# Causal attention between two feed-forward blocks: scoring four diagonal blocks under one mask, and moving less by transfer

**Profile.** One profiled execution on the slowest core, in us unless ns is written; L12 is line 12 of the kernel. 1 busy time (PEld: TensorE's weight loads), 2 busy tenths in 40 slices (PEclk: granted clock), 3 DMA queues, 4 the chain that ended last, 5 costly groups with the idle time before them and its releaser, 6 DMA issues. The chain is left out here.

```text
span 1291.0 us, 22970 instructions
## 1 busy us (share of the span) xinstructions
PE 1170.9 (91%) x7984; PEld 842.5 (65%) x7984; DVE 779.9 (60%) x1269; ACT 592.6 (46%) x1201; POOL 461.4 (36%) x789
## 2 busy tenths in 40 slices
PE   5899999999995789999999999999868999999998
PEld 4778877887884544544444454544326888888887
DVE  6567667667655857777777776777413354544341
ACT  3332333333331057766667765766644332333322
POOL 2464564564554012222222211222134435544432
PEclk9999999999997559999999987999868999999999
DMA  5013313303306322222222222222031110222100
GB/s 183 4 55 139 115 49 130 129 33 130 130 34 200 127 72 72 78 78 76 76 76 76 77 76 75 76 77 77 12 88 40 61 52 32 65 65 65 32 17 17
DMA packets 87158, 99.01 MB, mean 77 GB/s; under 512 B 17949, under 2 KB 53533, under 8 KB 87082
## 3 DMA queue, kind: packets, MB, share of 16 engines
q1 hardware_dynamic: 87082, 98.02, 24.7%
HBM read 59.43 MB, written 38.01 MB: 75 GB/s over the span
## 5 line engine op out<-in xcount | busy, mean ns | idle before, releaser
L579 DVE TENSOR_REDUCE part_max<-ps 128x2 f32<-128x1024 f32 (+3 forms) x384 | 352.6, 954 | 117.5 <-PE ps L562 84.6
L1075 ACT ACTIVATE prob<-ps 128x512 f32<-128x512 f32 (+3 forms) x768 | 335.2, 490 | 166.4 <-PE ps L1033 159.0
L1115 POOL TENSOR_SCALAR_AFFINE_SELECT prob<-prob 128x256 f32<-128x256 f32 x256 | 104.0, 406 | 436.5 <-ACT prob L1075 436.5
L268 POOL TENSOR_TENSOR hl<-hid,hh 128x512 fp32r<-128x512 f32 x128 | 167.2, 1316 | 224.1 <-ACT hh L222 223.2
L184 PE MATMUL ps<-xh,w_h 128*128 128x512 f32 x512 | 206.3, 403 | 12.4 <-DVE hid L246 8.7
L1033 PE MATMUL ps<-qst,kst 49*128 49x512 f32 (+3 forms) x768 | 180.0, 465 | 38.1 <-ACT prob L1075 31.8
L185 PE MATMUL ps<-xl,w_h 128*128 128x512 f32 x512 | 204.8, 400 | 0.0
L1033 PEld LDWEIGHTS ps<-qst,kst 49*128 49x128 f32 x768 | 77.8, 198 | 194.2 <-ACT prob L1075 167.9
L186 PE MATMUL ps<-xh,w_l 128*128 128x512 f32 x512 | 204.4, 399 | 0.0
L1048 PE MATMUL ps<-prob,vq 128*32 128x512 f32 (+3 forms) x1536 | 182.1, 560 | 0.0
L215 ACT ACTIVATE silu<-ps 128x512 f32<-128x512 f32 x128 | 76.6, 599 | 206.3 <-PE ps L186 200.1
(11 more groups left out here) (101 smaller groups left out, 1462.4 us busy)
## 6 DMA issues: line engine op xcount, KB each, us to landing
qst<-qk_scratch SPq DMA_DIRECT2D x192, 64.0 KB, 2.5
kst<-qk_scratch SPq DMA_DIRECT2D x192, 64.0 KB
qk_scratch<-rope_h SPq DMA_DIRECT2D x32, 256.0 KB, 2.1
qk_scratch<-rope_l SPq DMA_DIRECT2D x32, 256.0 KB, 2.0
v_scratch<-vaug SPq DMA_DIRECT2D x8, 1024.0 KB, 4.6
vq<-v_scratch SPq DMA_DIRECT2D x16, 512.0 KB, 4.1
xin<-x SPq DMA_DIRECT2D x8, 512.0 KB, 4.2
x_scratch<-xo SPq DMA_DIRECT2D x8, 512.0 KB, 3.2
```

The source lines that it names most:

```text
L268: pool.tensor_tensor(f.hl[:, ht, :], f.hid[:, r, :], f.hh[:, ht, :].bitcast(F32), ALU.subtract)\
L579: dve.tensor_reduce(part_max[:, g, i:i + NB + 1:NB, t0 // CH], ps[:, bank:bank + 2, 0:keys], AX.X, ALU.max).then_inc(max_ready, 1)
L1075: act.activation(prob[:, step % PROBS, 2 * g + hh, 0:w], ps[:, KEYED + at % 3, 0:w], ACT.Exp, scale=SCALE).then_inc(prob_ready, 1)
```

**Old kernel.**

| what | value |
|---|---|
| time, median of 3 executions | 1293.63 us (1291.83 to 1302.76) |
| the profiled execution: time, span | 1292.74 us, 1291.0 us |
| TensorE, VectorE, ScalarE, GpSimd busy, share of the span | 91%, 60%, 46%, 36% |
| mean granted TensorE clock | 0.932 of full speed |
| first-pass reductions on VectorE (384) | 352.6 us |
| exponentials on ScalarE (768) | 335.2 us |
| evacuations of the output bank, two per quad: start of the first and of the last | 471.3 us, 942.7 us |
| transfers: packets, bytes | 87158, 99.01 MB |

**Reference program.**

```python
x = x + 0.5 * ffn(layernorm(x))      # silu(x W1) * (x W3), Walsh-Hadamard over 1024, W2
x = x + attention(layernorm(x))
x = x + 0.5 * ffn(layernorm(x))

def attention(x):
    q, k, v = x @ Wq + bq, x @ Wk + bk, x @ Wv + bv     # 16 heads of 16
    q, k = rope(q), rope(k)
    scores = q @ k.T / sqrt(16)                          # causal, 1024 x 1024 per head
    return softmax(scores) @ v @ Wo + bo
```

**Patch.** The first pass of a pair of heads now has ten units in place of twelve pieces. Two units each hold the four diagonal blocks of 128 keys of one half of the sequence side by side in a bank; their mask is added by one set of four matmuls per unit, two over all 512 columns and two over the 256 columns that can be non-zero. The rest of the rows is scored without a mask, two short blocks sharing a unit where they fit. The maxima are kept in three slots per row in place of two. ORDER is written anew, with the banks of each step in it, and every step waits for the last use of its banks; 28 items run ahead of the attention stage in place of 30. The three banks of the keyed scores are used in turn, 4 and 5, 6 and 4, 5 and 6; in the last quad 2, 3 and 4, 5.

The scratch memory in DRAM is laid out so that a quad is loaded by 16 transfers of Q and K in place of 24, its output is stored by one transfer per half in place of four, and its sums are read back from there by one transfer in place of eight. The reciprocals come at the twentieth keyed step of the next quad in place of the tenth and are stored by two transfers in place of one. The layout of the loads of the output projection follows.

```diff
@@ -40,7 +40,7 @@
 QUADS = B * NH // 4
 NB = S // P
 NEG = -1e38
-NPIECE = 12
+NPIECE = 10
 SCALE = float(DH) ** -0.5
...
@@ -62,11 +62,11 @@
         dve_passed, pool_passed = sem("dve_passed"), sem("pool_passed")
 
 
-        qk_d = nc.dram_tensor("qk_scratch", [2, 2, NC, D, CH], F32, kind="Internal").ap()
+        qk_d = nc.dram_tensor("qk_scratch", [2, NC, NH, 2, DH, CH], F32, kind="Internal").ap()
         v_d = nc.dram_tensor("v_scratch", [TOK, NH * 32], F32, kind="Internal").ap()
         x1_d = nc.dram_tensor("x1_scratch", [TOK, D], F32, kind="Internal").ap()
-        att_d = nc.dram_tensor("att_scratch", [NC, D, CH], F32, kind="Internal").ap()
-        rec_d = nc.dram_tensor("rec_scratch", [QUADS, 4, S], F32, kind="Internal").ap()
+        att_d = nc.dram_tensor("att_scratch", [QUADS * 2, P, CH], F32, kind="Internal").ap()
+        rec_d = nc.dram_tensor("rec_scratch", [2 * QUADS, 4, CH], F32, kind="Internal").ap()
 
         ones_d = nc.dram_tensor("ones_scratch", [1, S], F32, kind="Internal").ap()
...
@@ -82,7 +82,7 @@
         sums, rec = sb("sums", [P, 32]), sb("rec", [P, 32])
         causal_raw, causal_r = sb("causal_raw", [P, 2, 2, P]), sb("causal_r", [P, 2, 2, P], F32R)
         ones = sb("ones", [1, S])
-        part_max, row_max = sb("part_max", [P, 2, 2 * NB, 2]), sb("row_max", [P, 2, 2 * NB])
+        part_max, row_max = sb("part_max", [P, 2, 3, 2 * NB]), sb("row_max", [P, 2, 2 * NB])
         negmax = sb("negmax", [2 * NB, 2, P], F32R)
         ps = ctx.enter_context(nc.psum_tensor("ps", [P, 8, CH], F32))
         GATE, LIN, YB, TB = (0, 1), (2, 3), 4, 6
...
@@ -333,12 +333,16 @@
         score_ready, max_ready, row_max_ready, part_set = sem("score_ready"), sem("max_ready"), sem("row_max_ready"), sem("part_set")
         negmax_loaded = [sem(f"negmax_loaded{r}") for r in range(2)]
         keyed_ready, prob_ready, masked_ready = sem("keyed_ready"), sem("prob_ready"), sem("masked_ready")
-        pv_ready, att_ready, att_stored = sem("pv_ready"), sem("att_ready"), sem("att_stored")
+        pv_ready, att_ready, att_stored = sem("pv_ready"), sem("att_ready"), [sem(f"att_stored{half}") for half in range(2)]
         sums_loaded, rec_ready, rec_stored = sem("sums_loaded"), sem("rec_ready"), sem("rec_stored")
-        SCORE, KEYED, ATT = 0, 4, 7
+        SCORE, ATT = 0, 7
         ROWS, HALF = 3 * DH, P // 2
 
-        PIECES = [(i, t0, min(CH, P * (i + 1) - t0)) for i in range(NB) for t0 in range(0, P * (i + 1), CH)]
+
+        UNITS = [(True, 0, [(i, P * i) for i in range(4)], P), (False, 1, [(1, 0), (5, CH)], P),
+                 (False, 1, [(2, 0), (6, CH)], 2 * P), (False, 1, [(3, 0)], 3 * P), (False, 2, [(4, 0)], CH),
+                 (True, 0, [(i, P * i) for i in range(4, 8)], P), (False, 2, [(5, 0)], CH), (False, 2, [(6, 0)], CH),
+                 (False, 1, [(7, CH)], 3 * P), (False, 2, [(7, 0)], CH)]
         NPAIR = 2
         TURN_DELAY = 1
...
@@ -369,29 +373,50 @@
         KEYS = [(s, g) for s in range(NSTEP) for g in range(NPAIR)]
         NKEY = len(KEYS)
 
-        ORDER = "KFVVKFFVKFFKVKKVKFKFKFVKFVKFFKFFKVKFFVKFFKVKFFKVKFFKVKFKFFKFKF"
-        AHEAD = 30
+
+        ORDER = """
+K45 V K64 F01 F23 K56 V F01 K45 V F23 K64 F01 K56 V K45 F23 K64 F01 F23
+        K56 V K45 F01 V V K64 F23 F01 K56 V K45 F23 F01 K64 F23 K56 V K45 F01
+        K64 F23 K56 V K45 F01 K64 F23 F01 K56 V K45 F23 V K64 F01 K56 F23
+        """.split()
+        AHEAD = 28
         CARRY = 3
+        LAST_GROUP = ((2, 3), (4, 5))
+
+        def early_banks(n):
+            return (0, 1) if n % 2 == 0 else (2, 3)
 
         def order():
 
+
             item, value = AHEAD, 0
+            exps, maxima = [0] * 7, [0] * 7
+            for n in range(AHEAD):
+                for bank in early_banks(n):
+                    maxima[bank] = n + 1
             for q in range(QUADS):
-                key, skip = 0, CARRY if q == 0 else 0
-                for kind in ORDER:
+                key, skip = 0, 0 if q else CARRY
+                for word in ORDER:
+                    kind, banks = word[0], tuple(int(bank) for bank in word[1:])
                     if kind == "K":
-                        yield "keyed", q, key
+                        if q == QUADS - 1:
+                            banks = LAST_GROUP[key % 2]
+                        yield "keyed", q, key, banks, max(exps[j] for j in banks), max(maxima[j] for j in banks)
+                        for hh in range(2):
+                            exps[banks[hh]] = 2 * (NKEY * q + key) + hh + 1
                         key += 1
                     elif kind == "F" and item < len(ITEMS):
-                        yield "item", q, item
+                        yield "item", q, item, banks, max(exps[j] for j in banks), max(maxima[j] for j in banks)
+                        for bank in banks:
+                            maxima[bank] = item + 1
                         item += 1
                     elif kind == "V" and skip:
                         skip -= 1
                     elif kind == "V":
-                        yield "values", value // NSTEP, value % NSTEP
+                        yield "values", value // NSTEP, value % NSTEP, (ATT,), 0, 0
                         value += 1
             while value < QUADS * NSTEP:
-                yield "values", value // NSTEP, value % NSTEP
+                yield "values", value // NSTEP, value % NSTEP, (ATT,), 0, 0
                 value += 1
 
         qst, kst, vq = [None] * 3, [None] * 3, [None] * 3
...
@@ -482,24 +510,28 @@
                 for j in range(TPC):
                     pool.tensor_tensor(f3.xin[:, j, :], f3.xin[:, j, :], bvo_s[:, 1, :], ALU.add).then_inc(bias_ready, 1)
             def store_att(sp, q, half):
-                b, u = q // 4, q % 4
                 sp.wait_ge(att_ready, 2 * q + half + 1)
-                for h in range(4):
-                    sp.dma_start(att_d[2 * b + half, bass.ds(64 * u + DH * h, DH), :],
-                                 att[32 * h:32 * h + DH, half, :]).then_inc(att_stored, 16)
-
-                    sp.dma_start(sums[32 * h + 16 * half:32 * h + 16 * half + 16, :],
-                                 att[32 * h + DH:32 * h + DH + 1, half, :]).then_inc(sums_loaded, 16)
+                sp.dma_start(att_d[2 * q + half, :, :], att[:, half, :]).then_inc(att_stored[half], 16)
+
+            def load_sums(sp, q):
+
+                for half in range(2):
+                    sp.wait_ge(att_stored[half], 16 * (q + 1))
+                if q:
+                    sp.wait_ge(rec_ready, q)
+                sp.dma_start(sums[:], att_d[2 * q:2 * q + 2, :, :].rearrange("e (h d) t -> (e h) d t", h=4)[:, DH, :]
+                             .rearrange("a (p n) -> a p n", n=32)).then_inc(sums_loaded, 16)
 
             def store_rec(sp, q):
                 sp.wait_ge(rec_ready, q + 1)
-                sp.dma_start(rec_d[q, :, :].rearrange("h (p n) -> (h p) n", n=32), rec[:])\
-                  .then_inc(rec_stored, 16)
+                for half in range(2):
+                    sp.dma_start(rec_d[QUADS * half + q, :, :].rearrange("h (p n) -> (h p) n", n=32),
+                                 rec[HALF * half:HALF * half + HALF, :]).then_inc(rec_stored, 16)
 
             def reciprocal(dve, q):
-                dve.wait_ge(sums_loaded, 16 * 8 * (q + 1))
+                dve.wait_ge(sums_loaded, 16 * (q + 1))
                 if later(q):
-                    dve.wait_ge(rec_stored, 16 * q)
+                    dve.wait_ge(rec_stored, 16 * 2 * q)
                 dve.reciprocal(rec[:], sums[:]).then_inc(rec_ready, 1)
...
@@ -513,17 +545,15 @@
                 b, u = q // 4, q % 4
                 for g in range(NPAIR):
                     for hh in range(2):
-                        f = 64 * u + 32 * g + DH * hh
-                        for n, part in enumerate((0, 1, 0)):
-                            r = HALF * hh + DH * n
-                            sp.dma_start(qst[a][g][r:r + DH, :].bitcast(F32).rearrange("r (u t) -> r u t", u=2),
-                                         qk_d[part, 0, bass.ds(2 * b, 2), bass.ds(f, DH), :]
-                                         .rearrange("u r t -> r u t")).then_inc(q_loaded[a], 16)
-                        for n, part in enumerate((0, 0, 1)):
-                            r = HALF * hh + DH * n
-                            sp.dma_start(kst[a][g][r:r + DH, :].bitcast(F32).rearrange("r (u t) -> r u t", u=2),
-                                         qk_d[part, 1, bass.ds(2 * b, 2), bass.ds(f, DH), :]
-                                         .rearrange("u r t -> r u t")).then_inc(k_loaded[a], 16)
+                        heads = 4 * u + 2 * g + hh
+                        for which, tile, loaded, parts in ((0, qst, q_loaded, ((0, 0, 2), (2, 0, 1))),
+                                                           (1, kst, k_loaded, ((0, 0, 1), (1, 0, 2)))):
+                            for n, part, count in parts:
```

(124 more changed lines are left out.)

**Outcome.** New time over old: 0.9637, so faster.

The changed kernel takes 1249.02 us (median of 3, 1248.92 to 1249.49) against 1293.63 us: a ratio of 0.9637, 95% interval 0.9573 to 0.9701. It is 44.6 us faster; 1268 us had been forecast.

A forecast was written before the change was run, and what follows sets the result against it. TensorE, fullest engine at 46.9 of 50 us and issuing in order, was taken to set the attention stage's pace; about 1.6 us less per quad, times sixteen, gave 25 us and 1268 us, range 1244 to 1292.

The forecast's parts named there:

- Fewer mask matmuls: TensorE, attention stage: sixteen mask groups per quad (4.3 us) become four wider ones (2.2 us), 2.1 us less per quad.
- More scoring matmuls: TensorE, scoring of a quad: same columns, but 72 matmuls in place of 48, about 0.5 us more per quad.
- The earlier turn: Row maxima of a quad: turned earlier with fewer transfers before them, which removes a wait of some tenths of a us.
- The sum at full clock: Attention stage: about 1.6 us less per quad, times sixteen quads 25 us.
- The clock: TensorE: fewer columns bring the lower granted clock more often; three more 8 us stretches, with waits, give 1300 us; slower: 0.09.
- The transfers: Transfers of a quad: fewer stand before the row maxima; sums and reciprocals move off any path that waits; no separate price.
- The last quad: End of the attention stage: only this quad gains a fourth bank for keyed scores; no time given.
- The keyed ring: Keyed steps of the attention stage: the ring of three banks is the former ring in another notation; no time given.

**Why the prediction was right in kind and short in size.**

The main cause of the gain is the mask: four diagonal blocks get it from 4 wide matmuls in place of 16 narrow ones of 128 columns. With the narrow masks put back, and everything else of the change kept, the kernel took 1281.4 us: 32.4 of the 44.6 us were lost again. Of the sixteen quads (four heads of one sequence each) the thirteen behind the first take, in the profiles, 31.18 us on average before (405.3 in all), 29.98 with the new units, order and transfers but the narrow masks, and 28.03 with the wide ones. So the masks give 1.95 us per quad, 25 us in thirteen; how the other 7 us of the 32 came about is not shown. (In the one execution profiled with narrow masks the half clock at the start of the stage lasted longer and quad 0 ended 17.6 us later, but it was slower than most, with a lower mean clock, 0.947 against 0.953 to 0.956.)

The other 1.20 us per quad come from the new units and order, with their banks and the shorter lead, which were not tried apart, and which need the fewer transfers. They are the difference of two things: 1.73 us per quad less lost to the granted clock, and 0.53 us more for a quad at full clock. Of the 22 us that the thirteen quads of before lost to the clock, 9.8 were one long fall, and why it is gone is not shown.

**Fewer mask matmuls: right.** They were priced at 2.1 us per quad, from 0.27 us for a group of before and an estimated 0.55 us for a group of now. The group of now took 0.40 to 0.52 us, and putting the narrow masks back lengthened the quad from 28.03 to 29.98 us: 1.95 us. That the two agree so well is in part luck, for both prices were high: four blocks with narrow masks took 0.90 us and not 4 x 0.27, and the errors nearly cancel. The Trainium skill (TensorE: Matmul & The Clock Gate, section "Back-to-back issue gap") gives a matmul of 128 columns about 81 ns in a sustained stream and one of 512 only 131, so that wide ones are cheaper by the column. The trace agrees in kind; the figure for narrow ones is too high here, for 16 of them took 0.90 us, 56 ns each.

**More scoring matmuls: not contradicted.** 0.5 us per quad was the price of 72 scoring matmuls in place of 48. With the narrow masks put back a quad at full clock takes 29.98 us, against 29.45 before. That is 0.53 us for the new units, with whatever the order and the banks do at full clock.

**The earlier turn: not shown to pay.** Turning the row maxima earlier was said to remove a wait of some tenths per quad; it is not in the sum. (The second pass needs these maxima as one more row of the queries.) Before, weight loads waited for that row for 5.6 us in all from 495 to 900 us, but no idle time of the matmuls is put down to it; in the changed kernel no wait is put down to it.

**The sum at full clock: right.** 1.6 us per quad was forecast; 29.45 to 28.03 is 1.42, 19.9 us in fourteen quads.

**The clock: the step that failed.** It entered the prediction as a danger alone ("with fewer columns TensorE falls more often into the lower granted clock"). What it gave back is the second half of the gain, and the sum had no term for it. The kernel before already lost 24 us to it: 14 quads took 436.4 us, where 14 at the pace of its full-clock quads would take 412.3; the changed kernel lost 3.2. The profile before said so: the clock of 0.93 in an ordinary 50 us stretch was one fall to half clock for 3.4 us per quad, about 1.3 us each (30.79 against 29.45). The prediction passes over it; only the 0.73 was taken for a fall. The changed kernel does fewer matmuls, and the clock stays at 1.00 from 479 to 879 us. So fewer columns did not bring the fall.

**What let the clock fall.** Ahead of a fall the kernel before scores narrow diagonal pieces and narrow keyed blocks, turns maxima, and has no value matmul for about 5 us (638.5 to 643.6, the last 1.7 us of it already at half clock). Moving one value step into that stretch, and nothing else, ended the short falls for ten quads in a row of the profiled execution. With the narrow masks put back into the new order they stayed away too, so within the quads it is the order and the units, not the masks, that keep the clock up. The late row of maxima was the other suspect. The fall at 641.9 us begins before any keyed (second-pass) step of the next quad waits (a weight load does, for 1.20 us, until 645.9; the trace names no cause), so that row is not the trigger there; but turning the maxima five units later in the new order put waits of 2.4 us into most quads, in which the clock fell, for 10.2 us: 1342.2 us in all. The Trainium skill (TensorE: Matmul & The Clock Gate, section "A second HAM failure mode: psum-queue depth-cycling") says of another kernel that frequent short pauses between groups of matmuls made the clock go to and fro. The trace is of that kind: the longest idle time shown in the stretch ahead of the fall is 0.46 us. That such pauses, and not the mix of matmuls, bring the fall is not shown.

**The transfers: right, and incomplete.** They were called off the path, and alone they measured nothing (1294.04 us, ratio 0.9999). But with the old transfers under the new scoring and order the kernel took 1362.0 us: eleven times TensorE stood 4.1 to 5.4 us for Q and K, 51.9 us in all, and the clock fell to half around these stands. They are a condition for the order, which the sum had no place for.

**The last quad** gained 5.1 us (44.5 to 39.4), named but not priced. With the narrow masks put back it still took 39.6, so it is not the masks. That its keyed steps have four banks there is one reason to think of; it was not tried alone.

**The keyed ring**, the three accumulator banks that the second pass uses in turn, was said to be the ring of before written otherwise. Nothing contradicts it: the banks follow in the same order, and no run needed another explanation.

**Open**: why the clock once stays at half for 27.3 us in the midst of the quads (764.8 to 792.1 before), and why the order of before collapses to 1350 to 1446 us when its first pass runs three items further ahead.

**What to carry to other kernels.**

Price a matmul change by the start of the next matmul, in wide and in narrow form; that gave 2.1 us where 1.95 was measured, though the price of each form by itself was off by more. A mean granted clock a little under 1.00 in a steady stage is not noise: look for its period, find what the engine does just ahead of each fall, and count its end as a possible gain. And a part that is worth nothing alone (fewer transfers, ratio 0.9999) can be what a new order stands on (5.2% slower than before without it), so undo parts as well as adding them.

**What the runs showed of the hardware that was not expected.**

- The clock can fall once per loop pass behind a stretch in which TensorE is busy 2.92 of 3.40 us and stands 0.46 us at most, and moving one group of value matmuls ended it (no short falls in ten quads in a row).
- A low clock can last while TensorE is busy: with the first pass of the old order three items further ahead, it ran at 0.60 to 0.65 of its clock through three 50 us stretches, 46 to 47 us busy in each, and executions of one kernel differed by 96 us. What keeps it there is open.
- A VectorE maximum over 1024 columns took 1220 ns for eight results per partition and 1224 ns for two.
